# Choice and experts in one block, token numbers placed through one-hot digits of 16 and 32

## The chip, the cores and the metric

The kernel runs on one core of one Trainium2 chip. The metric is device time in microseconds (us) of one execution, median of three runs. Engines: PE is TensorE, DVE VectorE, ACT ScalarE, POOL GpSimd, SP SyncE (here it only issues DMAs). Each engine runs its own instruction stream in order; streams meet at semaphores.

## The reference, cut to what matters

A token mixer of four layers and one attention layer give `h`, 4096 tokens of 256 features. Then comes an expert layer in which each of 8 experts picks its 512 tokens:

```python
xf = layernorm(h).reshape(4096, 256)
Sm = jax.nn.softmax(xf @ Wr + br, axis=-1)
G_t, idx_t = jax.lax.top_k(Sm.T, 512)          # per expert
tokens = xf[idx]
mid = silu(einsum('keh,ehf->kef', tokens, W_up[group]) + b_up)
out = einsum('kef,efh->keh', mid, W_down) + b_down
y = zeros_like(xf).at[idx].add(G[..., None] * out)
result = h + y
```

## The kernel before, in words

The program is a row of blocks, one after the other: `build_token_mixer`, `build_latent`, `build_attention`, `build_router`, `build_choice`, `build_experts`. A block ends when all its engines have ended; only then do the engines start on the next.

**Router.** Eight groups of 512 tokens, software-pipelined by `turn`. SP loads softmax sums and attention output; DVE inverts the sums (`invert`, L1518), scales (L1531), adds the residual, normalises; PE projects and computes the router's logits; DVE ends each group with the softmax into `probs` (L1578), which stays in SBUF as 128 partitions x 32 tiles x 8 experts. ACT's queue stores `h_new` to the output and the normalised rows to `x_rows` (4096 rows of 256 floats) in DRAM. POOL makes an identity and a spreading pattern first, later only `rstd` (L1507).

**Choice.** POOL makes constants (L1789 to L1805): identity, distances, 45 candidate bit patterns, counting patterns. DVE derives `same` and `earlier` (L1820 to L1825) and splits `probs` into three bf16 parts (L1830 to L1834). PE turns `probs` so that a partition holds part of one expert's values (L1922). Then 15 rounds find each expert's 512th largest value, two bits a round: DVE makes 3 candidates (L1840), counts hits in 256 values for each (L1842, with an accumulated output), PE sums the counts over the partitions of an expert (L1925, f32), DVE turns the sums into two bits (L1846, L1848, L1849). Everything in DVE's stream from here on waits for the instruction before it (`then`). Two passes of `ranks` (a scan on each half, then four f32 products on PE) number ties and chosen tokens; PE turns the slot numbers back (L1935) and DVE cuts them into digits of 128 and 4 (L1881 to L1885). Placing: DVE builds a one-hot of the 4-digit for all experts and multiplies it into five bf16 numbers per token (`info_col`, L1886, L1889); then for each expert a one-hot of the 128-digit, 128 x 4096 elements in four parts (L1904), and 32 small matmuls (L1942) sum the token number and the three gate parts into slots. Six small DVE operations form `slot_ids` and `slot_gates` (L1908 to L1915).

**Experts.** POOL makes an identity again (L2058, L2060), then gathers four times 128 rows for an expert by indirect DMA (L2072) and later scatter-adds the result (L2084). SP loads the weights of two experts ahead. ACT rounds weights to fp32r (L2158), DVE takes the rest (`split_weights`, L2111); likewise the turned rows (L2163, L2116). PE does each product in three parts (L2189 to L2191), ACT the silu (L2171), DVE bias and gate (L2135, L2140). At the start of an expert's `step` DVE copies its gates from `slot_gates` (L2120). Two buffers of everything alternate.

Of the kernel before, what the change touches and what calls it, by code (L numbers as in the profile page):

```python
# [5 lines left out]
P = 128  # L6
# [10 lines left out]
LN_EPS = 1e-5  # L17

# [1349 lines left out]
def build_router(nc, d, o_t, sums, h_in, h_rows, x_rows, probs):  # L1368
# [15 lines left out]
    GRP = 512  # L1384
# [5 lines left out]
    with ExitStack() as ctx:  # L1390
# [12 lines left out]
        ident = sb("ro_ident", [P, P])  # L1403
# [34 lines left out]
        aggregation_begun = sem("ro_aggregation_begun")  # L1438
        constants = sem("ro_constants")
# [49 lines left out]
        def _(pool):  # L1489
# [9 lines left out]
            for n, first in enumerate((0, LO)):  # L1499
# [3 lines left out]
                                   channel_multiplier=1).then_inc(set_up, 1)  # L1503
            with pool.Fori(0, GROUPS // PAR) as rnd:
# [6 lines left out]
        def _(dve):  # L1511
# [83 lines left out]

            run(dve, turn)
# [71 lines left out]
        def _(act):  # L1668
# [16 lines left out]
            def turn(g, i, k, now, after, before):  # L1685
# [11 lines left out]
                if now:  # L1697
# [4 lines left out]
                    act.dma_start(x_rows[bass.ds(g * GRP, GRP), :].rearrange("(t p) n -> p t n", p=P),  # L1702
# [5 lines left out]
def build_choice(nc, probs, n_chosen, slot_ids, slot_gates):  # L1708

# [5 lines left out]
    BITS = 30  # L1723
    STEPS = BITS // 2
    INFO = 5
    HOT_PER = 4
    with ExitStack() as ctx:
        def sb(name, shape, dt=F32):
            return ctx.enter_context(nc.sbuf_tensor(name, shape, dt))

        def psum(name, shape):
            return ctx.enter_context(nc.psum_tensor(name, shape, F32))

        def sem(name):
            return ctx.enter_context(nc.semaphore(name))

        ident = sb("ch_ident", [P, P])
        same = sb("ch_same", [P, P])
        earlier = sb("ch_earlier", [P, P])
        dist = sb("ch_dist", [P, P], I32)  # L1740
        dist_mod = sb("ch_dist_mod", [P, P], I32)
        dist_f = sb("ch_dist_f", [P, P])
        ones = sb("ch_ones", [P, P])
        slots = sb("ch_slots", [P, P], BF16)
        slot_cols = sb("ch_slot_cols", [P, TILES * E, SC])
        cand_bits = sb("ch_cand_bits", [P, STEPS, 3], I32)
        info = sb("ch_info", [P, TILES, E, INFO], BF16)
        rest = sb("ch_rest", [P, TILES, E])
        vals = sb("ch_vals", [P, 2, P])
        hit = [sb(f"ch_hit{k}", [P, 2, P]) for k in range(3)]  # L1750
        thr = sb("ch_thr", [P, 1], I32)
        cand = sb("ch_cand", [P, 3], I32)
        counts = sb("ch_counts", [P, 3])
        met = sb("ch_met", [P, 3])
# [194 lines left out]
def build_experts(nc, d, x_rows, slot_ids, slot_gates, out):  # L1949

    _, E, SC = slot_ids.shape
# [378 lines left out]
```

## Time and profile before

| | us |
|---|---|
| median of 3 runs (3639.35 to 3646.89) | 3640.78 |
| span of the profiled execution | 3635.0 |
| router, 3106.8 to 3333.0 in the profile | 226.2 |
| choice, 3333.0 to 3448.8 | 115.8 |
| experts, 3448.8 to 3635.0 | 186.2 |

The profiled execution has no time of its own beside its span; the median run is 5.8 us above that span. "Busy" counts what an engine executes, not its waits. In the views a row's time in brackets is the engine's idle time before it and what released it. L numbers are lines of the kernel before.

### The profile page before, as it was taken

The numbers are of one execution on the slowest core, as the hardware profiler recorded it, in microseconds if no ns is written. First come the engines' busy times: TensorE is split into PE (matmuls) and PEld (weight loads), VectorE is DVE, ScalarE is ACT, GpSimd is POOL, SyncE is SP. The second block draws the span as 40 slices with busy tenths as digits, with TensorE's granted clock in tenths as the row PEclk, the third lists the DMA queues.
The fourth block names the chain that finished last, engine by engine and source line by source line (L and its number), as shares of the span: only waits on it lengthen the run. The fifth ranks groups of instructions, "written<-read, shape, count | busy, mean of one in ns | idle before, by whom it ended". The sixth has DMA issues, their size and how long they took to land. (4 is left out here: it accounts for less than half of the span.)

```text
span 3635.0 us, 60300 instructions
## 1 busy us (share of the span) xinstructions
PE 3213.2 (88%) x15538; PEld 2267.8 (62%) x15538; DVE 2857.0 (79%) x5139; ACT 1659.6 (46%) x3015; POOL 1880.8 (52%) x2359
## 2 busy tenths in 40 slices
PE   6898999999589999999999999999999999785487
PEld 4666766666366666666666666666666666464376
DVE  6988888988588778878878778788778888565754
ACT  4444444444245545555555555545555555100054
POOL 3546455544345656656656566556566667201044
PEclk9999999999899999999999999999999999897589
DMA  3000000000100000000000000000000000441044
GB/s 119 21 7 24 1 25 6 12 1 1 62 6 13 10 10 12 9 12 11 9 12 12 9 11 11 11 9 11 11 11 11 10 8 12 148 152 41 8 136 99
DMA packets 66735, 100.28 MB, mean 28 GB/s; under 512 B 12112, under 2 KB 44112, under 8 KB 66128
## 3 DMA queue, kind: packets, MB, share of 16 engines
q1 hardware_dynamic: 48208, 74.11, 6.7%
q0 software_dynamic: 7680, 12.59, 1.7%
q10 hardware_dynamic: 10496, 9.51, 0.8%
q8 instruction: 146, 2.39, 0.3%
q14 instruction: 205, 1.68, 0.2%
HBM read 62.37 MB, written 33.82 MB: 26 GB/s over the span
## 5 line engine op out<-in xcount | busy, mean ns | idle before, releaser
L1079 POOL TENSOR_SCALAR at_e_hi<-at_e 128x512 fp32r<-128x512 f32 (+3 forms) x1280 | 827.7, 652 | 713.7 <-ACT at_e L1167 560.4
L1167 ACT ACTIVATE at_e<-at_ps_s 128x512 f32<-128x512 f32 (+3 forms) x1280 | 672.8, 530 | 639.3 <-PE at_ps_s L1266 325.1
L1225 DVE TENSOR_REDUCE at_part_max<-at_ps_max 128x1 f32<-128x512 f32 (+3 forms) x1280 | 754.1, 602 | 156.6 <-PE at_ps_max L1344 83.5
L1244 DVE TENSOR_TENSOR at_e_lo<-at_e,at_e_hi 128x512 fp32r<-128x512 f32 (+3 forms) x1024 | 719.0, 709 | 47.5 <-POOL at_e_hi L1079 42.5
L1341 PE MATMUL at_ps_max<-at_k_hh,at_q_hl 128*128 128x512 f32 (+3 forms) x1280 | 536.7, 434 | 70.7 <-DVE at_part_max L1225 48.6
L1279 PE MATMUL at_ps_o<-at_e_hi,at_v_hi 128*66 128x512 f32 (+3 forms) x1280 | 497.8, 389 | 11.8 <-DVE at_e_lo L1244 10.2
L1264 PE MATMUL at_ps_s<-at_q_hl,at_k_hh 128*128 128x512 f32 (+3 forms) x1280 | 481.3, 376 | 27.6 <-issue 22.1
L1266 PE MATMUL at_ps_s<-at_q_hm,at_k_lo 128*128 128x512 f32 (+3 forms) x1280 | 474.6, 371 | 0.0
L1281 PE MATMUL at_ps_o<-at_e_hi,at_v_lo 128*66 128x512 f32 (+3 forms) x1280 | 468.0, 366 | 0.0
L1280 PE MATMUL at_ps_o<-at_e_lo,at_v_hi 128*66 128x512 f32 (+3 forms) x1280 | 466.9, 365 | 0.0
L1068 POOL TENSOR_TENSOR at_e_lo<-at_e,at_e_hi 128x512 fp32r<-128x512 f32 (+2 forms) x256 | 335.3, 1310 | 47.2 <-POOL at_e_hi L1079 38.0
L428 DVE SCALAR_TENSOR_TENSOR tm_u<-tm_xin,tm_conv_w,tm_u 128x512 f32<-128x512 f32 x384 | 318.3, 849 | 44.8 <-ACT tm_xin L329 35.6
L1341 PEld LDWEIGHTS at_ps_max<-at_k_hh,at_q_hl 128*128 128x128 f32 x1280 | 250.4, 197 | 163.5 <-DVE at_part_max L1225 75.2
L1264 PEld LDWEIGHTS at_ps_s<-at_q_hl,at_k_hh 128*128 128x128 f32 x1280 | 246.8, 193 | 133.0 <-issue 26.0
L1266 PEld LDWEIGHTS at_ps_s<-at_q_hm,at_k_lo 128*128 128x128 f32 x1280 | 246.6, 193 | 39.5
L577 PE MATMUL tm_ring_a<-tm_x_hi,tm_w_in_hi 128*128 128x512 f32 x512 | 220.9, 431 | 45.5 <-DVE tm_x_lo L490 26.0
L609 PE MATMUL tm_ring_d<-tm_w_out,tm_u 128*128 128x256 f32 x1024 | 232.4, 384 | 7.8 <-POOL tm_u L307 7.6
L1281 PEld LDWEIGHTS at_ps_o<-at_e_hi,at_v_lo 128*66 128x66 f32 x1280 | 177.8, 139 | 91.9 <-issue 2.6
L1280 PEld LDWEIGHTS at_ps_o<-at_e_lo,at_v_hi 128*66 128x66 f32 x1280 | 179.7, 140 | 72.8 <-issue 10.5
L609 PEld LDWEIGHTS tm_ring_d<-tm_w_out,tm_u 128*128 128x128 f32 x1024 | 195.3, 192 | 40.6 <-POOL tm_u L307 9.8
L1279 PEld LDWEIGHTS at_ps_o<-at_e_hi,at_v_hi 128*66 128x66 f32 x1280 | 184.7, 144 | 52.4 <-DVE at_e_lo L1244 25.8
L282 POOL TENSOR_TENSOR tm_rstd<-tm_var_eps,tm_minus_half 128x4 f32<-128x4 f32 x32 | 33.6, 1050 | 336.7 <-DVE tm_var_eps L467 336.6
(262 smaller groups left out, 5856.8 us busy)
## 6 DMA issues: line engine op xcount, KB each, us to landing
attention_t<-at_o_sb SPq DMA_DIRECT2D x128, 128.0 KB
ro_o_slab<-attention_t SPq DMA_DIRECT2D x8, 2048.0 KB, 11.1
ex_w_up<-in_w_up SPq DMA_DIRECT2D x8, 768.0 KB, 4.1
ex_w_dn<-in_w_dn SPq DMA_DIRECT2D x8, 768.0 KB, 6.0
tm_done<-in_w_in SPq DMA_DIRECT2D x8, 512.0 KB, 5.1
h_mixed<-tm_done SPq DMA_DIRECT2D x8, 512.0 KB, 2.8
la_rows<-h_mixed SPq DMA_DIRECT2D x8, 512.0 KB, 4.5
ro_rows<-h_mixed SPq DMA_DIRECT2D x8, 512.0 KB, 5.3
```

Source lines behind the costliest of these rows:

```text
L609: mm = pe.matmul(ring_d[n % D_RING][:, j, :], y[:, c, t * P:(t + 1) * P], w_out[:, l, c, :], start=(c == 0), stop=(c == IC - 1))
L1068: pool.tensor_tensor(e_lo[sn % E_RING][:, off:], e[sn % E_RING][:, off:], e_hi[sn % E_RING][:, off:].bitcast(F32), ALU.subtract).then_inc( ...
L1079: pool.tensor_scalar(e_hi[sn % E_RING][:, off:], e[sn % E_RING][:, off:], 1.0, 1.0, ALU.mult, ALU.mult).then_inc(e_rounded.sem, 1)
L1167: act.activation(e[sn % E_RING][:, off:], ps_s[sn % S_RING][:, off:], ACT.Exp, scale=SCALE).then_inc(e_ready.sem, 1)
L1225: dve.tensor_reduce(part_max[:, i, u:u + 1], ps_max[n % MAX_RING][:, 0:w], AX.X, ALU.max).then_inc(max_read.sem, 1)
L1244: dve.tensor_tensor(e_lo[sn % E_RING][:, off:], e[sn % E_RING][:, off:], e_hi[sn % E_RING][:, off:].bitcast(F32), ALU.subtract).then_inc(e ...
L1264: pe.matmul(out[:, off:], k_hh[h][:, keys], q_hl[h][:, queries], start=True, stop=False)
L1266: mm = pe.matmul(out[:, off:], k_lo[h][:, keys], q_hm[h][:, queries], start=False, stop=not diagonal)
L1279: pe.matmul(out[:, off:], v_hi[b][:, kc, h, :], e_hi[i][:, off:], start=(kc == 0), stop=False)
L1280: pe.matmul(out[:, off:], v_hi[b][:, kc, h, :], e_lo[i][:, off:], start=False, stop=False)
L1281: pe.matmul(out[:, off:], v_lo[b][:, kc, h, :], e_hi[i][:, off:], start=False, stop=(s in ENDS)).then_inc(pv_done.sem, 1)
L1341: mm = pe.matmul(out[:, 0:w], q_hl[hn][:, i * P:(i + 1) * P], k_hh[hn][:, u * QB:u * QB + w], start=True, stop=not diagonal)
```

## The change

- `build_choice` and `build_experts` become one block, `build_routed`. SP's weight loads for the first two experts are issued at its start.
- The constants move into the router: POOL makes them after the router's own patterns and before its loop; DVE makes `same` (now bf16) and `earlier` (bf16) before the router's first `turn`. One identity, made in the router, serves all.
- A round: hits and counts are bf16, the sum over partitions is one bf16 matmul, and the three small DVE operations after it become two.
- The ranks of chosen and tied tokens come from one scan over 512 elements and two bf16 matmuls; fused DVE operations do the rest.
- Placing: slot numbers are cut into digits of 16 (column) and 32 (row). DVE builds both one-hots for all experts in eight parts of four tiles, fp16. ACT multiplies the column one-hot by the token number; 32 matmuls of 128 x 128 with 256 columns place all experts at once, of which only the blocks on the diagonal (`own`) are kept. A mask product, a reduction, a transpose and four small operations give `slot_ids`.
- Gates are not placed: SP writes `probs` behind each row of `x_rows` (rows of 264 floats, 4096 pieces of 32 bytes, ahead of the weight loads on the same queue), so they arrive with the gathered rows. POOL waits for that write before the first gather; the gates are copied out of the gathered rows, and a gather also waits for the copy of two experts before.
- The seven `split_weights` operations of the first expert move from DVE to POOL.

```diff
+            bits = 2 * CHOICE_STEPS
+            pool.iota(consts["dist"][:], pattern=[[-1, P]], base=P, channel_multiplier=1).then_inc(patterns, 1)
+            for s in range(CHOICE_STEPS):
+                for k in range(3):
+                    pool.memset(consts["cand_bits"][:, s, k:k + 1], (k + 1) << (bits - 2 * s - 2)).then_inc(patterns, 1)
+            pool.memset(consts["restart"][:], 1.0).then_inc(patterns, 1)
+            pool.memset(consts["own"][:], 1.0).then_inc(patterns, 1)
...
+            dve.wait_ge(patterns, 1)
+            dve.tensor_scalar(consts["dist_mod"][:], consts["dist"][:], E - 1, None,
+                              ALU.bitwise_and).then_inc(neighbours, 1)
+            dve.wait_ge(neighbours, 1)
+            dve.tensor_copy(consts["dist_f"][:], consts["dist_mod"][:]).then_inc(neighbours, 1)
...
             run(dve, turn)
...
+            sp.dma_start(x_rows[:, D:WIDE].rearrange("(t p) e -> p t e", p=P), probs[:]).then_inc(probs_out, 16)
             with sp.Fori(0, E // 2) as rnd:
...
+            for n in range(UP_PER + DN_PER):
+                raw, hi, lo = piece(0, n)
+                pool.wait_ge(w_rounded.sem, w_rounded.done(0, n + 1))
+                pool.sem_inc(split_begun, 1)
+                pool.tensor_tensor(lo, raw, hi.bitcast(F32), ALU.subtract).then_inc(w_split.sem, 1)
...
+            pool.wait_ge(probs_out, 16)
+            pool.wait_ge(slots_ready, QUADS)
             gather(0, 0)
...
+                dve.wait_ge(summed, s + 1)
+                then(dve.scalar_tensor_tensor(out=best[:, 1:4], in0=ps_c[:, 0:3], scalar=float(n_chosen),
+                                              in1=cand[:].bitcast(F32), op0=ALU.is_ge, op1=ALU.mult))
+                then(dve.tensor_reduce(best[:, 0:1], best[:], AX.X, ALU.max))
...
+            then(dve.tensor_tensor_scan(rank[:].rearrange("p a b t -> p (a b t)"),
+                                        consts["restart"][:].rearrange("p a t -> p (a t)"),
+                                        flags[:].rearrange("p a b t -> p (a b t)"), 0.0, ALU.mult, ALU.add))
...
+            for part in range(PARTS):
+                ts = slice(part * TP, (part + 1) * TP)
+                wide = [P, TP * E, COLS]
+                dve.tensor_tensor(in_col[:, ts].rearrange("p t e c -> p (t e) c"),
+                                  consts["col_iota"][:].unsqueeze(1).broadcast_to(wide),
+                                  slot_col[:, ts].rearrange("p t e -> p (t e)").unsqueeze(2).broadcast_to(wide),
+                                  ALU.is_equal).then_inc(cols_hot, 1)
+                wide = [P, TP * E, ROWS]
+                dve.tensor_tensor(in_row[:, ts].rearrange("p t e r -> p (t e) r"),
...
+            dve.wait_ge(placed, 1)
+            then(dve.tensor_tensor(placed_own[:], ps_i, consts["own"][:], ALU.mult))
+            dve.tensor_reduce(placed_ids[:], placed_own[:].rearrange("p e r -> p r e"), AX.X,
+                              ALU.add).then_inc(ids_placed, 1)
+            dve.wait_ge(turned, 5)
+            for j in range(QUADS):
+                dve.tensor_scalar(slot_ids[j * ROWS:(j + 1) * ROWS, :, :],
+                                  ps_o.rearrange("r (e s j) -> r e s j", e=E, j=QUADS)[:, :, :, j],
+                                  float(-FIRST_ID), None, ALU.add).then_inc(slots_ready, 1)
...
-                dve.tensor_copy(gate[i][:].rearrange("p (a s) -> p a s", a=1),
-                                slot_gates[:, bass.ds(e, 1), :]).then_inc(gates_ready.sem, 1)
+                dve.wait_ge(gathered[i], (rnd + 1) * (16 * SC))
+                dve.tensor_copy(gate[i][:].rearrange("p (s a) -> p s a", a=1),
+                                x[i][:, :, bass.ds(e + D, 1)]).then_inc(gates_ready.sem, 1)
...
-            split_weights(0, 0, range(UP_PER + DN_PER))
...
+            for t in range(TILES):
+                if t % TP == 0:
+                    act.wait_ge(cols_hot, t // TP + 1)
+                act.activation(id_col[:, t], in_col[:, t], ACT.Identity,
+                               scale=consts["ids"][:, t:t + 1]).then_inc(ids_hot, 1)
             round_rows(0, 0)
...
+            for t in range(TILES):
+                pe.wait_ge(ids_hot, t + 1)
+                pe.wait_ge(rows_hot, t // TP + 1)
+                mm = pe.matmul(ps_wide[:], id_col[:, t].rearrange("p e c -> p (e c)"),
+                               in_row[:, t].rearrange("p e r -> p (e r)"), start=(t == 0), stop=(t == TILES - 1))
```

## Rows read from the trace of the kernel before

**Rows 1.** The page: busy us, share of the span and instructions by engine.
```profile
PE 3213.2 (88%) x15538; PEld 2267.8 (62%) x15538; DVE 2857.0 (79%) x5139; ACT 1659.6 (46%) x3015; POOL 1880.8 (52%) x2359
```
**Rows 2.** Busy time by stretch: PE, PEld, DVE, ACT, POOL, PEclk, DMA share, GB/s.
```profile
3333.00:3343.60 10.60, 0.69 (x2) 0.29 (x2) 8.96 (x14) 0.00 (x0) 6.32 (x53) 0.50 0.01 2
3343.60:3384.90 41.30, 8.79 (x30) 7.49 (x30) 29.02 (x166) 0.00 (x0) 0.00 (x0) 0.50 0.00 0
3384.90:3399.00 14.10, 4.42 (x18) 3.85 (x18) 8.43 (x28) 0.00 (x0) 0.00 (x0) 0.50 0.00 1
3399.00:3448.80 49.80, 34.77 (x256) 26.67 (x256) 47.14 (x52) 0.00 (x0) 0.00 (x0) 0.50 0.00 0
3448.80:3465.70 16.90, 1.94 (x8) 1.57 (x9) 5.25 (x10) 4.52 (x9) 9.23 (x14) 0.50 0.78 264
3465.70:3635.00 169.30, 148.69 (x920) 129.05 (x920) 89.53 (x166) 93.58 (x162) 81.96 (x69) 0.94 0.44 104
```
**Rows 3.** Timeline, end of router and start of choice (start us, us, engine, line).
```profile
3332.83 0.19 DVE L1578 TENSOR_TENSOR probs<-ro_exps,ro_total 128x32 f32<-128x32 f32 x1
3334.01 0.69 PE L1922 MATMUL ch_ps_t<-ch_ident,probs 128*128 128x128 f32 x2 [2.58 <-POOL ch_ident L1791]
3334.12 1.54 POOL L1797 MEMSET ch_cand_bits<- 128x1 int32 x45
3334.20 1.69 DVE L1820 TENSOR_SCALAR ch_dist_mod<-ch_dist 128x128 int32<-128x128 int32 x1 [1.17 <-POOL ch_cand_bits L1797]
3335.92 0.23 DVE L1821 CAST ch_dist_f<-ch_dist_mod 128x128 f32<-128x128 int32 x1
...
3342.84 0.62 DVE L1837 COPY ch_vals<-ch_ps_t 128x128 f32<-128x128 f32 x2
```
**Rows 4.** Timeline, DVE at the start of the router.
```profile
3112.85 3.34 DVE L1518 RECIPROCAL ro_inv<-ro_sum_rows 16x512 f32<-16x512 f32 x1 [10.36 <-DMA ro_sum_rows<-attention_sums]
...
3118.95 0.69 DVE L1531 TENSOR_TENSOR ro_o_scaled<-ro_o_slab,ro_ps_inv 128x512 f32<-128x512 f32 x1 [1.33 <-DMA ro_o_slab<-attention_t]
```
**Rows 5.** Timeline, second half of the second choice round.
```profile
3347.91 0.59 PE L1925 MATMUL ch_ps_c<-ch_counts,ch_same 128*128 128x3 f32 x2 [2.17 <-DVE ch_hit L1842]
3348.53 0.16 DVE L1846 TENSOR_SCALAR_CACHE_REDUCE ch_met<-ch_ps_c 128x3 f32<-128x3 f32 x1 [0.68 <-PE ch_ps_c L1925]
...
3348.93 0.16 DVE L1849 TENSOR_TENSOR ch_thr<-ch_thr,ch_digit_bits 128x1 int32<-128x1 int32 x1
3349.12 0.16 DVE L1840 TENSOR_TENSOR ch_cand<-ch_cand_bits,ch_thr 128x3 int32<-128x3 int32 x1
```
**Rows 6.** Timeline, two neighbouring f32 products of two passes each.
```profile
3386.98 0.59 PE L1929 MATMUL ch_ps_c<-ch_counts,ch_earlier 128*128 128x1 f32 x2 [2.73 <-DVEq L1859]
...
3387.43 0.56 PE L1930 MATMUL ch_ps_c<-ch_counts,ch_earlier 128*128 128x1 f32 x2
```
**Rows 7.** DVE, groups by line and shape: busy us, mean ns, idle before.
```profile
L438 DVE TENSOR_TENSOR_SCAN tm_hs<-tm_decay,tm_state_tail,tm_hs 128x512 f32<-128x512 f32 x32 | 41.1, 1285 | 1.1
L1904 DVE TENSOR_TENSOR ch_hot<-ch_slots,ch_slot_row_e 128x1024 bf16<-128x1024 bf16 x32 | 37.1, 1220 | 0.3
...
L1842 DVE TENSOR_SCALAR_CACHE_REDUCE ch_hit<-ch_vals,ch_cand 128x256 f32<-128x256 f32 x45 | 19.2, 477 | 0.5
```
**Rows 8.** ACT, one group by line and shape, same columns.
```profile
L1167 ACT ACTIVATE at_e<-at_ps_s 128x128 f32<-128x128 f32 x128 | 34.6, 271 | 56.5 <-PE at_ps_s L1268 30.9 <-DVE at_e_lo L1244 25.2
```
**Rows 9.** POOL, one group by line and shape, same columns.
```profile
L1068 POOL TENSOR_TENSOR at_e_lo<-at_e,at_e_hi 128x512 fp32r<-128x512 f32 x192 | 283.0, 1474 | 34.0 <-POOL at_e_hi L1079 29.2 <-POOL at_q_hm L1091 4.5 <-PE at_ps_o L1281 0.2
```
**Rows 10.** Timeline, POOL's first copy of slot numbers in the experts block.
```profile
3450.09 0.18 POOL L2067 COPY ex_ids_from<-slot_ids 128x4 int32<-128x4 int32 x1
```
**Rows 11.** Chain that ended last, the first expert's last gather.
```profile
3455.12 7.06 DMA ex_x<-x_rows,ex_ids_from
```
**Rows 12.** The gathered tile: time from issue to landing, all 32 gathers.
```profile
DMA to landing us min/median/max: 2.7/2.9/7.8
```
**Rows 13.** DMA queues, 3270 to 3335: packets, MB, share of 16 engines (ACT's stores).
```profile
q10 hardware_dynamic: 3168, 3.15, 13.7%
```

More of the change, by code:

```diff
@@ L1949, in build_experts @@
-def build_experts(nc, d, x_rows, slot_ids, slot_gates, out):
-    _, E, SC = slot_ids.shape
-    D = x_rows.shape[1]
+    BITS = 2 * CHOICE_STEPS
+    ROWS, COLS = SLOT_ROWS, n_chosen // SLOT_ROWS
+    QUADS = P // ROWS
+    assert COLS * E == P and QUADS * SC == COLS
+    FIRST_ID = -(TILES * P // 2)
+    PARTS = 8
+    TP = TILES // PARTS
+    D = out.shape[1]
+    WIDE = D + E
     KC = D // P
@@ L2103, in _, with then @@
         def _(dve):
[L2104 removed]
+            for ev in (gates_ready, y_step, y_ready, x_split, mid_split):
                 dve.sem_inc(ev.sem, ev.start)
+            n = [0]
+            def then(instruction):
+                n[0] += 1
+                instruction.then_inc(step_done, 1)
+                dve.wait_ge(step_done, n[0])
+            then(dve.memset(best[:], 0.0))
+            then(dve.memset(halves[:], 0.0))
+            then(dve.memset(ends[:], 0.0))
@@ new lines, in _ @@
+            for kind in range(2):
+                for i in range(2):
+                    then(dve.scalar_tensor_tensor(out=rank[:, kind, i], in0=rank[:, kind, i],
+                                                  scalar=offset[:, 2 * kind + i:2 * kind + i + 1],
+                                                  in1=flags[:, kind, i], op0=ALU.add, op1=ALU.mult))
+            then(dve.scalar_tensor_tensor(out=rank[:, 1], in0=rank[:, 1], scalar=need[:, 0:1], in1=rank[:, 1],
+                                          op0=ALU.is_le, op1=ALU.mult))
@@ new lines, in _ @@
+            then(dve.tensor_scalar(spare[:], rank[:, 1], 0.0, offset[:, 4:5], ALU.is_gt, ALU.mult))
+            then(dve.tensor_tensor(rank[:, 0], rank[:, 0], spare[:], ALU.add))
+            then(dve.scalar_tensor_tensor(out=rank[:, 0], in0=rank[:, 0], scalar=-1.0, in1=rank[:, 1],
+                                          op0=ALU.add, op1=ALU.add))
+            dve.sem_inc(ends_ready, 1)
+            dve.wait_ge(turned, 4)
+            for i in range(2):
+                then(dve.tensor_copy(slot_int[:, i * HALF:(i + 1) * HALF, :].rearrange("p t e -> p (t e)"),
+                                     ps_t[i]))
```

364 lines of the change are left out of this document (143 added, 221 removed).

## The prediction

> **What bounds the kernel now.** I read the page first, then the busy time by stretch, then the timeline of the stretches that the change touches, the groups by line for durations, and the chain of waits last. The page [rows 1] shows TensorE busy for 88% of the span; that is an average over stages, and the change touches none of the stages that make it so. The stretches tell more [rows 2]: from 3333.0 to 3448.8 all of the time is the choice, and there TensorE runs at half its speed (granted 0.50, that is 1.2 of 2.4 GHz) and is mostly idle. The engine that sets the end of each stretch is VectorE: 8.96 of 10.6 us, 29.0 of 41.3, 8.4 of 14.1 and 47.1 of 49.8 us busy. In the second and third of these the rest is the round trip to TensorE and back; in the fourth VectorE is simply full. Nothing runs beside the choice (ScalarE and the transfers are at zero), so each microsecond that it loses comes off the end, until the first gather is on its way. After that come 16.9 us until the first expert's first product, at a DMA share of 0.78: the gathers wait for slot numbers and run beside the weight loads. From 3465.7 on TensorE is busy for 148.7 of 169.3 us, and the change leaves this work alone.
>
> **The change part by part.** Seven terms, each the time of a stretch before minus what I make of it.
>
> *Start of the choice, 8.7 us gained.* Before, the last `probs` ends at 3333.02, and VectorE has the turned values copied at 3343.46 [rows 3]; the turned values were there from 3334.70 (3334.01 plus 0.69), and 8 us went into masks and three-way splits. After, the block needs about 0.5 us to start (before, the identity held TensorE back until 3334.01), 0.69 for the two transposes and 0.62 for the two copies: 1.9 us in place of 10.6. Bounds: 1.4 to 2.6 us, so a gain of 8.0 to 9.2.
>
> *Rounds, 6.6 us.* 41.3 us over 15 rounds is 2.75 us each [rows 2]. One of the small dependent operations of VectorE goes: they follow each other at 0.19 us (3348.93 to 3349.12) [rows 5]. The f32 sum is two passes through TensorE; products of two passes follow each other at 0.45 us [rows 6], so one pass is 0.22, and the bf16 sum needs one only. The trace of before has no bf16 product of this shape at this clock; the saving lies between 0.1 and 0.4 us, and I take 0.25, the pass and a little for a lighter weight load. The three counts stay as they are: 256 elements with an accumulated output take 0.477 us [rows 7], and I give the bf16 output nothing. Per round 0.44 us, 15 times 6.6; bounds 4.5 to 9.
>
> *Ranks and digits, 4.0 us.* Before 14.1 us [rows 2]. After, in VectorE's order: two flag operations 0.95; one scan of 512 elements 1.3 (1.285 in the mixer [rows 7]); three small copies 0.45; TensorE there and back 0.7; two small ones 0.4; four fused operations of 128 elements at 0.39; four of 256 at 0.42 to 0.53, in all 1.9; two transposes with hand-over 0.84 [rows 3]; two copies 0.66; four casts and digit operations at 0.33. The sum is 10.1. Bounds 9 to 11: gain 3 to 5.
>
> *Placing, 32.4 us.* Before 49.8 us [rows 2], of which 32 comparisons of 1024 bf16 elements at 1.22 us each alone, 1.14 where they follow closely (37.1 busy over 32 is 1.16 [rows 7]). After, each of eight parts is 512 plus 1024 elements. The same operand shapes (one counting pattern, one value repeated along the innermost run) ran at about one element a cycle: 1.16 us for 1024, about 0.6 for 512, so 1.74 a part and 13.9 for all. ScalarE's 32 multiplications of 128 elements lie beside that: its 128-element pass from PSUM takes 0.271 us [rows 8], I add 0.1 for the SBUF source and the scale and take 0.3 from one to the next, 1.2 a part, below the 1.74. TensorE needs 256 columns at 1.2 GHz, 0.21 us, times four, 0.85 a part. So VectorE paces. Behind it come the last four matmuls 1.1, mask product and reduction 1.1, the transpose 0.5, four small writes of `slot_ids` 0.7: 17.4 in all. Were these 32 products and the tail each half as long again, it would be 19; were ScalarE at 0.54 a piece (see the rivals), 21. Bounds 15 to 22: gain 28 to 35.
>
> *Hand-over, 1.2 us.* Before, POOL copies the first slot numbers at 3450.09, 1.3 us after the choice's end: block start and another identity [rows 10]. After, it stands at its wait and goes on within 0.1. What is queued behind that wait on POOL is only the gathers. From the copy to the last of four gather issues nothing changes.
>
> *First gather, 3.5 us.* The last of the first four gathers took 7.06 us to land [rows 11], beside the weight loads; the median of all is 2.9 and the least 2.7 [rows 12]. After, the loads are issued at the block's start, more than 60 us earlier, and are done. Rows of 1056 bytes in place of 1024 are a little more; I take 3.5 us. Bounds: 7.06 (no gain) to 2.9 (4.2).
>
> *Set-up moved into the router, 2.8 us lost.* DVE's six operations stand ahead of its first reciprocal, which starts at 3112.85 when its sums have landed [rows 4]. Their input is ready when POOL has made the router's own patterns, about 3111.8. Undisturbed they are 0.23 us each plus hand-over (the cast of 128 elements [rows 3]), 1.7 us: end near 3113.6, 0.8 late. But beside POOL's burst of memsets the first of them took 1.69 us and ended only when the burst did [rows 3]. POOL's burst is now some 3 us long and followed by three selections; I put their end at 3115.8, 3 us late. The first scaling at 3118.95 waited for its transfer by a hair more than for the sums [rows 4], so 0.2 us of that is covered: 2.8 lost. Bounds 0.6 to 5; the late one has all six run after POOL's last selection, near 3316.5. The router is a chain of VectorE and TensorE from there, so a late start is not caught up. The Trainium skill, "GPSIMD Engine Reference", section "1. Specifications", says that GpSimd's ways into SBUF are shared with VectorE and contended by two-port or two-input instructions; by that rule alone the six would wait for all of POOL's burst, which is the late bound of this term.
>
> *At nothing.* The weight split of expert 0 leaves DVE, where it had hidden under the wait for the gather; on POOL it hides under the rounds (seven operations, at most 1.47 us each [rows 9], 10 us of some 60). The gate copy waits for rows that PE has already needed. A gather's new wait for the gates two experts before is met well before POOL, held by its scatters, gets there; uncovered it would cost a small copy, some 0.2 us, per expert. The write of `probs` is 4096 pieces over 16 engines, 256 each. The nearest packets are ACT's stores of 1 KB: 13.7% of 16 engines over 65 us for 3168 packets is 45 ns each [rows 13], so 11.5 us, under 64 us of choice; behind it on SP's queue the weights still land in time.
>
> **Sum.** 8.7 + 6.6 + 4.0 + 32.4 + 1.2 + 3.5 - 2.8 = 53.6 us. The span goes from 3635.0 to 3581.4; the median run lies 5.8 us above the span, so 3587.2 us, 1.5% less.
>
> **The rivals.**
> *VectorE is held back by POOL in the rounds* (8%). POOL's seven splits fall into the rounds; beside POOL's burst DVE's first mask operation took seven times its time [rows 3]. Against it: that was a plain operation on one SBUF tensor; the counts at 0.477 us for 256 elements look like one element a cycle and may not meet POOL at all. If all were lost, 7 splits are 9 us: 3596.
> *ScalarE paces the placing* (8%). From 0.44 us per 128-element operation it is slower than VectorE's part. At 0.54, twice the row from PSUM [rows 8], 32 of them take 17.3 us in place of 13.9: 3591.
> *The 16-bit comparisons run at two elements a cycle* (4%): 6.5 us less, 3581. The bf16 ones of the same shape did not [rows 7].
> *The write of `probs` is late, and the kernel slower than before* (3%). This is the one wait that all gathers and, on the queue, all weights stand behind. It decides from 64 us on: 250 ns a piece, 5.5 times a packet of 1 KB; it eats the whole gain at 118 us, 460 ns a piece, and from 125 us, 490 ns, the kernel is slower by over 0.2%: 3648 and more. Pieces of 32 bytes have no row here. The Trainium skill, "DMA: Bandwidth & Descriptors", section "Specifications", says that below 512 bytes the engine reads, modifies and writes; at twice my price it would be 23 us and still hidden.
> *The gain is not there* (1%): the gathers land no earlier because something else holds the first expert; I see nothing in the rows for it.
>
> **How the numbers follow.** The forecast has 76%, with a range of its own from 3579 to 3600. All gaining terms at their low bounds and the router at its dear one give 8.0 + 4.5 + 3 + 28 + 1 + 0 - 5 = 39.5 us, 3601; the other way 9.2 + 9 + 5 + 35 + 1.3 + 4.2 - 0.6 = 63, 3578. The first three rivals end inside or near that. Range 3577 to 3602. A measurement here tells about 0.2%, 7 us, from no change. Faster by more than that 96%, within it 1%, slower 3%.
>
> **What would show it.** Transposes of `probs` within 1 us of the last softmax; rounds of 2.3 us; 10 us from the last round to the first one-hot; one-hot parts at 1.74 us with TensorE waiting for rows, not for ScalarE; the first gather some 64 us after the block's start, landing in 3 to 4 us; 169 us from the first product to the end; the first reciprocal of the router near 3116 rather than 3113. Wrong it would be through a wait of POOL for `probs`, rounds beyond 2.6 us, or ScalarE at the head of placing.

## The result, and the profile after

The changed kernel takes 3585.11 us (median of 4 runs, 3581.28 to 3585.78) beside 3643.84 us for the kernel before (4 runs, 3639.35 to 3647.16): a ratio of 0.984, 95% interval 0.9828 to 0.9853. In a second set of five runs it took 3587.94 us, ratio 0.9849 (0.9834 to 0.9864). The forecast was 3587.2 us.

The page of the changed kernel, busy time by engine. It answers to [rows 1]: TensorE's share rises by a point although its busy time falls by 29 us, since the span falls by 51.

```profile
PE 3184.6 (89%) x15286; PEld 2239.2 (62%) x15286; DVE 2817.8 (79%) x5066; ACT 1671.0 (47%) x3047; POOL 1883.7 (53%) x2365
```

Busy time by stretch of the changed kernel, columns as in [rows 2]. The rows are the router, the start of the choice, the rounds, ranks and digits, the placing, the first gather with the first products, and the rest.

```profile
3110.10:3339.85 229.75, 178.99 (x768) 137.20 (x768) 126.25 (x254) 17.06 (x36) 16.52 (x69) 0.86 0.39 134
3339.85:3342.05 2.20, 0.66 (x2) 0.29 (x2) 0.77 (x6) 0.00 (x0) 0.00 (x0) 0.50 0.35 24
3342.05:3376.00 33.95, 2.79 (x15) 1.55 (x15) 28.20 (x135) 3.32 (x7) 7.55 (x7) 0.50 0.33 103
3376.00:3385.30 9.30, 0.90 (x4) 0.42 (x4) 7.53 (x23) 0.00 (x0) 0.00 (x0) 0.50 0.00 0
3385.30:3403.00 17.70, 8.49 (x33) 3.81 (x33) 15.72 (x22) 10.21 (x32) 0.00 (x0) 0.50 0.00 0
3403.00:3418.20 15.20, 5.84 (x17) 4.67 (x18) 1.56 (x3) 2.03 (x3) 10.25 (x13) 0.50 0.30 81
3418.20:3583.70 165.50, 145.02 (x912) 125.98 (x911) 89.55 (x166) 92.85 (x162) 80.31 (x67) 0.95 0.45 106
```

Taken from the same events in both traces, the stretches compare as follows (us; "forecast" is the term of the sum on record):

| stretch | before | after | gained | forecast |
|---|---|---|---|---|
| all ahead of the router's first memset | 3106.86 | 3110.12 | -3.3 | 0 |
| router, first memset to end of last `probs` | 226.16 | 229.73 | -3.6 | -2.8 |
| start of the choice, to the first round | 10.59 | 2.20 | 8.4 | 8.7 |
| 15 rounds | 41.27 | 33.98 | 7.3 | 6.6 |
| ranks and digits | 14.17 | 9.30 | 4.9 | 4.0 |
| placing, to the last `slot_ids` | 49.71 | 17.53 | 32.2 | 32.4 |
| `slot_ids` to POOL's copy (hand-over) | 1.33 | 0.17 | 1.2 | 1.2 |
| last of the first four gathers, issue to landing | 7.06 | 2.77 | 4.3 | 3.5 |
| first expert's first product to the end | 169.3 | 169.4 | 0 | 0 |

The column of gains adds to 51.4 us, and the spans differ by 3635.0 - 3583.7 = 51.3. From the last `probs` to the end the kernel before takes 301.98 us and the changed one 243.85, a gain of 58.1; second profiles of both (see the experiments) give 58.6 for the same part.

The medians above differ by 58.7 us, more than the spans. Wherever one execution has both a time and a span, the time is 1.7 to 2.1 us longer. The 5.8 us between the first span of before and its median belong to different executions: about 4 of them are there because the profiled execution was shorter than the median one.

The placing, groups by line of the changed kernel from 3385 to 3403 (busy us, mean ns, idle before):

```profile
L2141 ACT ACTIVATE ch_id_col<-ch_in_col,cc_ids 128x128 f16<-128x128 f16 x32 | 10.2, 390 | 35.3 <-DVE ch_in_col L2047 35.3
L2052 DVE TENSOR_TENSOR ch_in_row<-cc_row_iota,ch_slot_row 128x1024 f16<-128x1024 f16 x8 | 9.8, 1221 | 0.0
L2165 PE MATMUL ch_ps_wide<-ch_in_row,ch_id_col 128*128 128x256 f16 x32 | 8.1, 407 | 9.1 <-DVE ch_in_row L2052 9.1
L2047 DVE TENSOR_TENSOR ch_in_col<-cc_col_iota,ch_slot_col 128x512 f16<-128x512 f16 x8 | 5.5, 687 | 0.0
```

VectorE has no idle time before either comparison; ScalarE waits for VectorE's columns, TensorE for its rows. The comparison of 1024 elements takes 1221 ns, as long as the one of before [rows 7]; there are 8 of them in place of 32.

Start of the choice, timeline of the changed kernel, where [rows 3] had masks and splits:

```profile
3339.66 0.19 DVE L1607 TENSOR_TENSOR probs<-ro_exps,ro_total 128x32 f32<-128x32 f32 x1
...
3340.62 0.66 PE L2152 MATMUL ch_ps_small<-cc_ident,probs 128*128 128x128 f32 x2 [2.37 <-PEq L1392]
...
3341.39 0.62 DVE L1996 COPY ch_vals<-ch_ps_small 128x128 f32<-128x128 f32 x2 [0.40 <-PE ch_ps_small L2152]
```

Two rounds of the changed kernel, one that POOL's splits meet and the end of one that they don't, beside [rows 5]:

```profile
3354.72 0.19 PE L2155 MATMUL ch_ps_small<-ch_counts,cc_same 128*128 128x3 bf16 x1 [2.32 <-DVE ch_hit L2001]
3354.95 0.16 DVE L2005 SCALAR_TENSOR_TENSOR ch_best<-ch_ps_small,ch_cand 128x3 f32<-128x3 f32 x1 [0.28 <-PE ch_ps_small L2155]
3355.14 0.16 DVE L2007 TENSOR_REDUCE ch_best<-ch_best 128x1 f32<-128x4 f32 x1
3355.18 3.74 POOL L1935 TENSOR_TENSOR ex_w_dn_lo<-ex_w_dn,ex_w_dn_hi 128x512 fp32r<-128x512 f32 x3
3355.33 1.15 DVE L1998 TENSOR_TENSOR ch_cand<-cc_cand_bits,ch_best 128x3 int32<-128x3 int32 x1
3356.51 0.48 DVE L2001 TENSOR_SCALAR_CACHE_REDUCE ch_hit<-ch_vals,ch_cand 128x256 bf16<-128x256 f32 x1
...
3358.47 0.47 DVE L1998 TENSOR_TENSOR ch_cand<-cc_cand_bits,ch_best 128x3 int32<-128x3 int32 x1
...
3371.71 0.16 DVE L1998 TENSOR_TENSOR ch_cand<-cc_cand_bits,ch_best 128x3 int32<-128x3 int32 x1
```

The product of the counts takes 0.19 us where f32 took 0.59, and VectorE waits 0.28 us for it where it waited 0.68. An undisturbed round is 2.15 us. In three rounds the opening operation, `ch_cand` with two inputs in SBUF, took 0.51, 1.15 and 0.47 us in place of 0.16 while POOL split the weights. It ends when a split ends: POOL's three splits from 3355.18 take 1.25 us each (3.74 over 3, an estimate), so the first ends near 3356.43 and the last at 3358.92, and `ch_cand` ends at 3356.48 and 3358.94. The counting operations kept 0.48 us beside the same splits.

The start of the router, timeline of the changed kernel, where [rows 4] had the reciprocal alone:

```profile
3114.94 1.55 POOL L1514 MEMSET cc_cand_bits<- 128x1 int32 x45
3115.03 2.25 DVE L1626 TENSOR_SCALAR cc_dist_mod<-cc_dist 128x128 int32<-128x128 int32 x1 [9.27 <-POOL cc_cand_bits L1514]
...
3116.89 0.32 POOL L1516 MEMSET cc_own<- 128x256 f32 x1
...
3117.32 0.28 DVE L1629 CAST cc_dist_f<-cc_dist_mod 128x128 f32<-128x128 int32 x1
...
3117.63 0.67 DVE L1631 TENSOR_SCALAR cc_same_f<-cc_dist_f 128x128 f32<-128x128 f32 x1
...
3118.70 0.45 POOL L1530 TENSOR_SCALAR_AFFINE_SELECT cc_own<-cc_own 128x256 f32<-128x256 f32 x1
3118.86 0.41 DVE L1636 SCALAR_TENSOR_TENSOR cc_earlier<-cc_dist_f,cc_same_f 128x128 bf16<-128x128 f32 x1
3119.20 3.33 DVE L1547 RECIPROCAL ro_inv<-ro_sum_rows 16x512 f32<-16x512 f32 x1
```

The reciprocal starts 9.08 us after the router's first memset; before, it was 5.99 us and the engine waited for a transfer. The first mask operation ends at 3117.28. That is 0.8 us after POOL's 45 memsets (3116.49) and 0.07 after the two larger memsets right behind them, of which the last ends at 3117.21. So it was held past the burst, by all of POOL's memsets in a row.

The first gather of the changed kernel, in the chain that ended last ([rows 11] before):

```profile
3408.06 2.77 DMA ex_x<-x_rows,ex_ids_from
```

And the write of `probs` into the rows, in the list of DMA issues (KB, us from issue to landing):

```profile
x_rows<-probs SPq DMA_DIRECT2D x1, 128.0 KB, 4.6
```

### The profile page after: what moved, and what is told of

Same layout as the page of the kernel before. It is cut to its first block and busy times, and to the rows that moved or that the text cites. A ratio compares the mean times of both kernels' runs of the same rounds, so it can differ in the third digit from the quotient of the medians.

```text
span 3583.7 us, 59464 instructions
## 1 busy us (share of the span) xinstructions
PE 3184.6 (89%) x15286; PEld 2239.2 (62%) x15286; DVE 2817.8 (79%) x5066; ACT 1671.0 (47%) x3047; POOL 1883.7 (53%) x2365
```

## The experiments

Four questions were left: what the set-up in the router costs, and whether it alone explains the router's 3.6 us; what holds the rounds back; what the bf16 sums are worth; and whether the placing and the gather's landing have the causes that the prediction gave them. Each edit is made to the changed kernel. Most of them ran once. The executions of one kernel differ by more than most of these edits are worth (nine of the changed kernel: 3579.5 to 3590.8 us), so the readings rest on stretches of the traces and not on the run's time. Below, "start" is the time from the router's first memset to its first reciprocal.

**Masks late.** VectorE's six mask operations move from the router's start to a place near its end, where VectorE waits for the last logits.

```diff
-            dve.wait_ge(patterns, 1)
-            dve.tensor_scalar(consts["dist_mod"][:], ...
...
-            run(dve, turn)
+            def masks():
+                dve.wait_ge(patterns, 1)
...
+            turn(GROUPS - 1, 1, GROUPS // PAR - 1, True, False, True)
+            masks()
+            turn(GROUPS, 0, GROUPS // PAR, False, False, True)
```

> The changed kernel, with VectorE's six mask operations moved from ahead of the router's first turn to the gap before its last one, where VectorE waits over 5 us for TensorE. Theory (the router became 3.57 us longer, 229.73 for 226.16 us from POOL's first memset to the last softmax, because these six stand ahead of the first reciprocal): the reciprocal starts 6.0 us after POOL's first memset instead of 9.1, and the stretch is 226.2 to 226.7 us. Rival (POOL's longer set-up, or the two-step load queue, delays the router): the stretch stays at 229 us or more.

Measured: 3579.79 us, span 3577.7; start 6.28 us, router 225.85 us. Timeline of this kernel near the end of its router:

```profile
3326.44 0.22 DVE L1627 TENSOR_SCALAR cc_dist_mod<-cc_dist 128x128 int32<-128x128 int32 x1
...
3327.62 0.29 DVE L1637 SCALAR_TENSOR_TENSOR cc_earlier<-cc_dist_f,cc_same_f 128x128 bf16<-128x128 f32 x1
3332.86 0.19 DVE L1595 TENSOR_TENSOR ro_logits<-ro_ps_l,ro_b_r 128x32 f32<-128x32 f32 x1 [4.95 <-PE ro_ps_l L1691]
```

There the six take 1.5 us and lie wholly under the wait of 4.95 us that follows them. The router is 3.9 us shorter than in the changed kernel's first trace.

**Burst waits.** POOL's 45 memsets wait until VectorE's six operations are done.

```diff
             pool.iota(consts["dist"][:], pattern=[[-1, P]], base=P, channel_multiplier=1).then_inc(patterns, 1)
+            pool.wait_ge(neighbours, 6)
             for s in range(CHOICE_STEPS):
```

> The changed kernel, with POOL waiting for the six mask operations after its first pattern and only then making the other constants. Theory (VectorE's mask operations are held by POOL's burst of memsets): the six need 1.7 us instead of 4.2, the first reciprocal starts about 6.9 us after POOL's first memset instead of 9.1, and the router is 227.2 us. Rival (the six cost this much by themselves, through their waits on each other): still 9.1 us and 229.7.

Measured: 3585.16 us, span 3583.2. Timeline of this kernel at the start of its router:

```profile
3115.14 0.23 DVE L1627 TENSOR_SCALAR cc_dist_mod<-cc_dist 128x128 int32<-128x128 int32 x1 [9.28 <-POOL cc_dist L1511]
...
3116.32 0.29 DVE L1637 SCALAR_TENSOR_TENSOR cc_earlier<-cc_dist_f,cc_same_f 128x128 bf16<-128x128 f32 x1
3116.67 1.42 POOL L1515 MEMSET cc_cand_bits<- 128x1 int32 x41 [1.56 <-DVE cc_earlier L1637]
3117.00 3.34 DVE L1548 RECIPROCAL ro_inv<-ro_sum_rows 16x512 f32<-16x512 f32 x1 [0.38 <-DMA ro_sum_rows<-attention_sums]
```

With POOL still, the first mask operation takes 0.23 us in place of 2.25 and the six are done in 1.5 us; the reciprocal waits for its transfer again, and the start is 6.76 us in place of 9.08. So it is POOL's work beside them, not their number, that makes the six dear. Yet the router took 229.29 us, 0.4 less than 229.73, where 227.2 was expected. The rest of the router was longer; the repeats below bear on that.

**Splits on VectorE.** Expert 0's weight splits go back from POOL to VectorE, behind the placing; VectorE runs its own split without the wait on POOL's.

```diff
-            for n in range(UP_PER + DN_PER):
-                raw, hi, lo = piece(0, n)
-                pool.wait_ge(w_rounded.sem, w_rounded.done(0, n + 1))
-                pool.sem_inc(split_begun, 1)
-                pool.tensor_tensor(lo, raw, hi.bitcast(F32), ALU.subtract).then_inc(w_split.sem, 1)
...
+            split_weights(0, 0, range(UP_PER + DN_PER))
             split_rows(0, 0)
```

> The changed kernel, with the first expert's seven weight splits back on VectorE, after the slot numbers are written. Theory (POOL's splits stretch the rounds through the candidates' two-input operation): 15 rounds take 15 x 2.153 = 32.3 us instead of 34.0, every candidate operation 0.16 us; the splits lie under the 9.8 us wait for the gather and the first product starts no later after the slot numbers. Rival (the long rounds come from the weight transfers or the scalar engine's rounding running beside them): still 34.0.

Measured: 3581.84 us, span 3580.1; rounds 32.33 us. The opening operation of the rounds, one group of this kernel from 3338 to 3372:

```profile
L1991 DVE TENSOR_TENSOR ch_cand<-cc_cand_bits,ch_best 128x3 int32<-128x3 int32 x15 | 2.4, 162 | 0.5
```

All fifteen take 0.16 us, and the 1.65 us that the rounds had lost are back, although the weight transfers and ScalarE's rounding still lie beside the rounds: POOL's splits were the cause. But 1.0 of them goes out again at the gather, which was not expected. Timeline of this kernel:

```profile
3398.47 1.96 DVE L2063 TENSOR_TENSOR ex_w_up_lo<-ex_w_up,ex_w_up_hi 128x384 fp32r<-128x384 f32 x4
3398.61 0.47 POOL L1935 COPY ex_ids_from<-slot_ids 128x4 int32<-128x4 int32 x1 [70.82 <-DVE slot_ids L2055]
3400.01 1.41 POOL L1940 DMA_INDIRECT ex_x<-x_rows,ex_ids_from  x1 [0.93 <-POOL ex_ids_from L1935]
...
3401.72 1.35 POOL L1940 DMA_INDIRECT ex_x<-x_rows,ex_ids_from  x1 [0.30 <-issue]
```

In the changed kernel POOL's copy is 0.19 us and the first two issues 1.11 and 0.95: beside VectorE's splits POOL is the slower one. From the last `slot_ids` to the end of the first expert's first two `ex_x_lo` it is 12.34 us in place of 11.34.

**Counts in f32.** The counts, the masks and the prefix sums' small tiles are f32 again, with the new, shorter round.

```diff
-        "same": sb("cc_same", [P, P], BF16),
-        "earlier": sb("cc_earlier", [P, P], BF16),
+        "same": sb("cc_same", [P, P]),
+        "earlier": sb("cc_earlier", [P, P]),
...
-        counts = sb("ch_counts", [P, 3], BF16)
+        counts = sb("ch_counts", [P, 3])
```

> The changed kernel, with counts, end values and both neighbour masks in f32 as in the kernel before. Theory (the bf16 sum gives most of what a round gained: 0.60 us, of which 0.19 is the removed operation): a round of 2.153 us becomes 2.56, TensorE's product 0.59 instead of 0.18 us, 15 rounds 6.1 us longer. Rival (one pass less is 0.22 us, the rest comes from the two fused operations): a round of 2.37 us, 3.3 us longer in all.

Measured: 3589.91 us, span 3587.9; an undisturbed round 2.55 us, all fifteen 40.38 with 2.1 us lost to POOL's splits; ranks and digits 10.09 us. Timeline of this kernel, one round's sum:

```profile
3348.51 0.50 PEld L2155 LDWEIGHTS ch_ps_small<-ch_counts,cc_same 128*128 128x128 f32 x2 [2.05 <-DVE ch_hit L2001]
3348.51 0.59 PE L2155 MATMUL ch_ps_small<-ch_counts,cc_same 128*128 128x3 f32 x2 [1.97 <-DVE ch_hit L2001]
...
3349.14 0.16 DVE L2005 SCALAR_TENSOR_TENSOR ch_best<-ch_ps_small,ch_cand 128x3 f32<-128x3 f32 x1 [0.68 <-PE ch_ps_small L2155]
```

The trace of before has 2.75 us a round, this one 2.55, the changed kernel 2.15: the operation that is gone is worth 0.20 a round, the bf16 sum 0.40, and 0.79 more once, in the ranks. The two weight loads of the f32 product take 0.50 us together; the bf16 one takes 0.10.

**Weights late.** The expert weights are requested only when the slot numbers are there, as in the kernel before, with the splits on VectorE; all else stays as changed.

```diff
+            sp.wait_ge(slots_ready, QUADS)
             with sp.Fori(0, E // 2) as rnd:
...
-            round_weights(0, 0, 64)
             for t in range(TILES):
...
+            round_weights(0, 0, 64)
             round_rows(0, 0)
```

> The changed kernel with the weight splits on VectorE, and SyncE issuing the expert weights only once the slot numbers are written, as a separate block would; ScalarE rounds them after the one-hots. Theory (the first gather's 7.06 us before came from the weight loads beside it, and the gain of 4.3 us from their being done): the last of the first four gathers lands in 6 to 7.5 us instead of 2.8, and the first product starts 4 us later after the slot numbers, 15.5 us instead of 11.5. Rival (the gather is slow when it is the first after a long rest of its queue, whatever runs beside it): it lands in 3 us and the start of the first product moves only as far as the weights make it.

Measured: 3591.46 us, span 3589.7; rounds 32.33, placing 17.5. The last of the first four gathers in this kernel's chain:

```profile
3409.70 7.40 DMA ex_x<-x_rows,ex_ids_from
```

7.40 us beside the weight loads and 2.77 without them, with the same rows and the same placing. The run with the splits on VectorE and the weights early, which differs from this one only in when the weights are loaded and rounded, had 2.79. From the slot numbers to the first product it is 16.1 us in place of 11.5 in the changed kernel and 12.5 in that run. So the transfers beside it are what makes the landing late.

**Digits of 64 and 8.** Slot numbers split as 64 rows by 8 columns: an eighth part of the placing is 256 plus 2048 elements of comparison in place of 512 plus 1024.

```diff
-SLOT_ROWS = 32
+SLOT_ROWS = 64
```

(with the tiles that follow from it)

> The changed kernel with digits of 8 and 64 in place of 16 and 32: 72 one-hot elements per token and expert instead of 48, 32 matmuls of 64 columns by 512 instead of 128 by 256. Theory (VectorE's elements pace the placing, one a cycle plus some 0.07 us an operation): a part takes 0.33 + 2.2 = 2.5 us instead of 1.74, the eight 20.4 instead of 13.9, and with 512 columns at 0.43 us each in the last four matmuls the stretch from first one-hot to slot numbers is 25 us instead of 17.5. Rival (ScalarE's passes or TensorE pace it): ScalarE's pass gets shorter (64 elements), so no longer than 18.5 us.

Measured: 3589.26 us, span 3587.5; placing 24.98 us in place of 17.53. Groups by line of this kernel, 3381 to 3407:

```profile
L2052 DVE TENSOR_TENSOR ch_in_row<-cc_row_iota,ch_slot_row 128x2048 f16<-128x2048 f16 x8 | 18.3, 2282 | 0.0
...
L2141 ACT ACTIVATE ch_id_col<-ch_in_col,cc_ids 128x64 f16<-128x64 f16 x32 | 8.5, 336 | 39.9 <-DVE ch_in_col L2047 39.9
...
L2047 DVE TENSOR_TENSOR ch_in_col<-cc_col_iota,ch_slot_col 128x256 f16<-128x256 f16 x8 | 3.3, 417 | 0.0
```

A part takes 2.54 us in place of 1.74: 768 elements more for 0.80 us, 1.04 ns each, the rate at which the row comparison itself grew (1.06 us for 1024 more), while ScalarE and its 32 operations got lighter. VectorE's comparisons pace the placing. One thing came with it: the start of the router is 9.83 us here and 9.08 with the digits of 32 and 16. The mask `cc_own` that POOL fills and selects is twice as large in this kernel. VectorE's first mask operation ends here 0.08 us after the memset of `cc_own` (3116.88 and 3116.80), as it did with the smaller one.

**Both: masks late and splits on VectorE**, timed in five rounds, beside the changed kernel again in the same five.

> The changed kernel with both repairs: masks made before the router's last turn and the weight splits on VectorE. Theory: the router is 3.3 us shorter, the rounds 1.7: 5 us less than the changed kernel, about 3580 us against its 3585. Rival (the masks or the splits come onto the path where they now stand): no shorter than the changed kernel.

> The changed kernel once more, in the same rounds as the one with both repairs, so that the two can be compared with the same runs of the kernel before: ratio 0.984 to it, about 3585 us.

Measured: 3583.32 us, ratio 0.9845 (0.9831 to 0.9858), beside 3587.94 us, 0.9849 (0.9834 to 0.9864). By stretches it is as in the two runs alone: start 6.55, rounds 32.34, slot numbers to the end of `ex_x_lo` 12.30. The medians are 4.6 us apart, near the 5 expected, but the intervals of the ratios overlap almost wholly, so the times don't part them.

**Both, splits held back.** VectorE starts the splits only when POOL has issued the first four gathers.

```diff
+            dve.wait_ge(ids_from_ready.sem, ids_from_ready.done(1))
             split_weights(0, 0, range(UP_PER + DN_PER))
             split_rows(0, 0)
```

> Masks after the router's last mixing step (as in the run of the masks alone) and the first expert's weight splits on VectorE, but VectorE now waits for POOL's copy of the second expert's slot numbers, that is until the first four gathers are issued, before it splits. Theory (VectorE's splits slowed POOL's gather issues by 1 us): rounds 32.3 us, slot numbers written to end of the first x_lo 11.3 us as in the changed kernel and not 12.3, since the splits (6 us) then fit under the flight of the last gather and the rounding of the rows. Router start 3 us earlier. Span near 3577 to 3579 plus what the clock does in the router, ratio to before near 0.983. Rival (the 1 us came from elsewhere, or the splits now run late): the stretch stays at 12.3 us or grows towards 14, since 6 us of splits begin only when the last gather is issued, 2.8 us before it lands.

Measured: 3582.78 us, ratio 0.9828 (0.9815 to 0.9841), span 3581.3. Timeline of this kernel:

```profile
3400.75 0.19 POOL L1944 COPY ex_ids_from<-slot_ids 128x4 int32<-128x4 int32 x1 [70.86 <-DVE slot_ids L2064]
3401.86 1.11 POOL L1949 DMA_INDIRECT ex_x<-x_rows,ex_ids_from  x1 [0.92 <-POOL ex_ids_from L1944]
3403.27 0.95 POOL L1949 DMA_INDIRECT ex_x<-x_rows,ex_ids_from  x1 [0.30 <-issue]
...
3406.96 1.97 DVE L2072 TENSOR_TENSOR ex_w_up_lo<-ex_w_up,ex_w_up_hi 128x384 fp32r<-128x384 f32 x4 [6.38 <-POOL ex_ids_from L1944]
```

Copy and issues have their old times, and from the slot numbers to the first product it is 11.48 us, as in the changed kernel (11.47), while the rounds stay at 32.35 and the start at 6.15. By these stretches this is the best version: 2.9 us at the start of the router and 1.0 to 2.7 in the rounds against the changed kernel. Its ratio has the lowest middle, but the interval overlaps with that of the changed kernel, so the time alone doesn't prove a gain that small.

**Three kernels again**, each profiled once more, for the rest of the router: the kernel before, masks late, and burst waits.

> A second profiled execution of the kernel before. Theory (the router's length from its first reciprocal to its last softmax moves with the stretches in which TensorE is granted half its clock, and these fall differently in each execution of the same program): first memset of the router's patterns to the first reciprocal again 6.0 us; first reciprocal to last softmax anywhere in 217.5 to 222.5 us, long where the granted clock is low. Rival (the set-up in the router lengthens that stretch itself): 220.2 again.

> Same program as the run of the masks alone. Theory: 6.3 us to the first reciprocal again, and then 217.5 to 222.5 us, not tied to the 219.6 of the first execution. Rival: 219.6 again within 0.3.

> Same program as the run in which POOL's memsets wait for VectorE's masks. Theory: 6.8 us to the first reciprocal again, and then less than the 222.5 us of the first execution if the clock falls less, so a router shorter by up to 5 us than then. Rival (the late memsets and selections cost the router time further on): 222.5 again within 0.3.

Measured: 3645.44 us, 3585.73 us and 3581.84 us. The row by stretch from the first reciprocal to the last `probs`, of the kernel before in its second profile:

```profile
3119.14:3341.76 222.62, 180.54 (x768) 138.76 (x768) 122.21 (x248) 15.14 (x33) 8.08 (x8) 0.87 0.37 132
```

and of the kernel with digits of 64 and 8, the shortest of all:

```profile
3119.32:3336.83 217.51, 175.27 (x768) 133.72 (x768) 122.23 (x249) 14.88 (x32) 8.09 (x8) 0.90 0.37 129
```

The same 768 products, VectorE busy for 122.2 us in both, and a granted clock of 0.87 and 0.90. All fourteen profiles (us):

| profile | first memset at | start | first reciprocal to last `probs` | granted clock in it |
|---|---|---|---|---|
| before, first and second | 3106.86, 3112.54 | 5.99, 6.60 | 220.17, 222.62 | 0.89, 0.87 |
| changed, first and second | 3110.12, 3112.87 | 9.08, 9.09 | 220.65, 220.74 | 0.88, 0.88 |
| splits on VectorE | 3108.07 | 9.08 | 219.93 | 0.89 |
| counts in f32 | 3109.89 | 9.07 | 218.16 | 0.88 |
| weights late | 3113.23 | 9.08 | 220.79 | 0.88 |
| digits of 64 and 8 | 3109.49 | 9.83 | 217.51 | 0.90 |
| masks late, first and second | 3108.57, 3113.05 | 6.28, 6.39 | 219.57, 221.28 | 0.89, 0.87 |
| burst waits, first and second | 3110.24, 3108.09 | 6.76, 6.31 | 222.53, 220.72 | 0.87, 0.87 |
| both, and both held back | 3109.14, 3110.40 | 6.55, 6.15 | 221.46, 222.65 | 0.87, 0.87 |

The two columns behave differently. The start hardly moves for a given version: 9.07 to 9.09 in five profiles with the masks first (9.83 with the larger `cc_own`), 5.99 to 6.76 in the eight where they aren't in the way. There it waits for a transfer, and repeats gave 6.60 where 6.0 was expected (before) and 6.31 where 6.8 was (burst waits). So at the start the set-up costs 9.08 less the mean of 6.30 for the two profiles of before, 2.8 us.

The rest of the router moves by 5 us. The same program took 220.17 and 222.62 us (before), with TensorE busy for 177.29 and 180.54 us over the same 768 products. The longer stretches have the lower granted clock, but not in step with it: 218.16 and 220.79 us both stand at 0.88. That the clock is the cause, and not a companion, is therefore likely and not shown. Burst waits, at 222.53 in its first profile and 220.72 in its second, lost and regained 1.8 us there.

How much of the 2.8 us reaches the router's end is less clear. At the second of the eight groups it is all there: `probs` of that group starts 86.1 to 86.9 us after the first memset in the six profiles with the masks first, 82.7 to 85.0 in the other eight, 3.0 us apart in the mean. At the last `probs` the two sets overlap: 227.2 to 229.9 us and 225.9 to 229.3, with means of 228.8 and 227.8, 1.1 us apart. These profiles don't settle whether 1 or 3 us remain, and the 3.6 us of the first pair of traces is one draw from that spread (the second pair has 0.6).

## Why the prediction was right

The main mechanism was as written: VectorE sets the end of every stretch of the choice, and what VectorE loses there comes off the end. One smaller step missed, POOL's splits at nothing, and another, that a late start of the router is not caught up, is left in doubt. By its steps:

- *Start of the choice*: 8.4 us for 8.7. Block start, two transposes and two copies, 2.2 us in place of the 1.9 put down.
- *Rounds*: 7.3 us for 6.6, within the bounds, but as the sum of two misses. The bf16 sum was put at 0.25 us a round, "the pass and a little for a lighter weight load"; counts in f32 showed 0.40, 6 us over the rounds, with the weight load falling from 0.50 to 0.10 us. The operation that goes was worth its 0.19 to 0.20. Against that stand 1.7 us that POOL's splits took.
- *Rival, VectorE held back by POOL in the rounds*: it is there, at 1.0 to 2.7 us in seven profiles against 32.33 to 32.35 us without the splits, and not at the 9 us of its full price. The reason given against it holds for the counts, which kept 0.48 us. What was overlooked is the small operation with two inputs in SBUF: it waits for the split that is under way. Splitting the weights on POOL was costed at nothing, and that step failed by these 1 to 2.7 us. The Trainium skill, "GPSIMD Engine Reference", section "1. Specifications", says that GpSimd shares its ways into SBUF with VectorE and that instructions with two SBUF inputs or in a two-port mode contend there; the trace agrees for `ch_cand` (0.16 to 1.15 us) and for the counts (one input, 0.48 us throughout).
- *Ranks and digits*: 4.9 us for 4.0. About half of the 0.9 is the trip to TensorE and back, put at 0.7 us and measured at 0.31 (3378.49 to 3378.80, the wait of the copy `ch_offset<-ch_ps_small`); the rest is spread over the other items, each off by less than 0.2 us.
- *Placing*: 32.2 us for 32.4. One-hot parts 1.74 us apart as put down, the 1024 comparison at 1.22; TensorE's four products 1.01 us for 0.85 and ScalarE's four passes 1.27 for 1.2, both with waits for VectorE in every part. Digits of 64 and 8 confirmed the rate with a second size, and with it the rivals "ScalarE paces" and "two elements a cycle" are out.
- *Hand-over*: 1.2 us for 1.2.
- *First gather*: 4.3 us for 3.5. Rows of 1056 bytes land in 2.77 us, no later than the median of 1024-byte rows had [rows 12], where 3.5 us had been put down. Weights late gave the cause, 7.40 us.
- *Set-up in the router*: 2.8 us lost for 2.8 at the start, over all profiles, and 3.0 at the second group. The late bound was worked out from POOL's last selection, "near 3316.5", which stands for 3116.5. The step "a late start is not caught up" is not borne out by the profiles as a whole: at the router's end the means are 1.1 us apart, within a scatter of 4 us. The reciprocal came at 3119.2 and not near 3116 only because the stages ahead ended 3.3 us later.
- *At nothing*: the write of `probs` is 4.6 us and not 11.5. 4096 pieces over 16 engines in 4.6 us are at most 18 ns each, where I had taken the 45 ns of a 1 KB packet. The rival that stood on it, the only one slower than before, was a factor of 14 from the 64 us of cover. The Trainium skill, "DMA: Bandwidth & Descriptors", section "Specifications", says that below 512 bytes the engine reads, modifies and writes. No run here shows whether it did; whatever it did for a piece fitted into 18 ns. The gates' copies are 0.16 us under other work, and from the first product on it is 169.4 us as before.

What wasn't in the sum: the stages ahead of the router ended 3.3 us later in the profiled execution of the changed kernel. They are unchanged, and their end moves from 3106.86 to 3113.23 over fourteen profiles (3106.86 and 3112.54 for the kernel before alone). This did not enter the forecast, which is the median before, less 53.6: the span of 3635.0 and the 5.8 us above it cancel (3640.8 - 53.6 = 3587.2).

That the forecast came within 2.1 us of the median is in part luck. The median before was 3640.78 us on record and 3643.84 with a fourth run, 3.1 higher; against it the gain was 58.7 us and not 53.6, 5.1 more. The two offset. Over all executions on record, 24 of before and nine of the changed kernel, the means are 3642.6 and 3585.6, 57 us apart (95% interval 54 to 60). The stretches agree: behind the router the sum has 56.4 us and the two pairs of profiles 58.1 and 58.6, from which 1 to 3 us are lost in the router. So the sum was some 3 us too low. About 2 of them lie behind the router (rounds 0.7, ranks 0.9 and gather 0.8 more than put down; start and placing 0.5 less); the rest, if it isn't scatter, lies in the router's loss.

## What to carry to other kernels

In a serial stretch where one engine sets every end, count that engine's elements and its small dependent operations, and take rates from rows of the same operand shape: 32 comparisons of 1024 elements became 8 of 1024 and 8 of 512, and the time followed to within 0.2 us. When work is moved to POOL "under" a chain on VectorE, look in that chain for operations with two inputs in SBUF, and when it is moved back, for POOL's DMA issues beside it; both may be small and still on the path. Terms of 2 or 3 us are read from a short stretch (here up to the first reciprocal), over several profiles, and not from the whole stage or the span; whether such a loss is still there at the stage's end is a question of its own.

## What the hardware showed unexpectedly

- A VectorE operation of 128x3 elements with two SBUF inputs took 0.47 to 1.15 us in place of 0.16 beside POOL's splits, while a 256-element counting operation with one input kept 0.48 us.
- It goes the other way too: beside VectorE's splits POOL's copy of 4 slot numbers took 0.47 us for 0.19, and issuing a gather 1.41 and 1.35 us for 1.11 and 0.95.
- A row of POOL memsets (45 of one element per partition, then 512 and 256 elements) held VectorE's 128x128 operation until the last of them was done, 2.25 us; with POOL still it took 0.23.
- 4096 pieces of 32 bytes were written in 4.6 us from issue to landing; spread over 16 engines, that is at most 18 ns a piece.
- The router from its first reciprocal on, the same 768 products each time, took 217.5 to 222.7 us over fourteen profiles, with a mean granted clock of 0.90 to 0.87; one and the same program took 220.2 us at 0.89 and 222.6 at 0.87.
